# A graph layer and eight experts on one core: when the fifth expert's weights come back, and the order of the slots at the seam

## The edit

Expert 4's two halves are requested inside layer two by the slot loop, instead of in one piece behind it. The other six halves go out in the order W1 of 5, W2 of 5, W1 of 6, W1 of 7, W2 of 6, W2 of 7, and there are two semaphores: the first unit's first product waits for the four W1 halves, the second unit's for the four W2 halves as well. `wr` moves behind the room that GELU's output takes, so that the first GELU waits for the last `x2` and not for the last logits. Half of the last-but-one block's logits and all of the last block's move behind the split of the second unit; ScalarE's last copy of layer two moves behind the first affine step. The choice, the counts and all later steps of the late list move one or two units later, and the late list becomes ready in unit 16 instead of 15.

```diff
     w = sb("_w", [P, KF, D], fp32)
-    wr = sb("_wr", [P, EXPERTS, D], fp32)
     agg = sb("_agg", [P, 2, D], fp32)
...
     x = sb("_x", [P, 2, D], fp32)
+    assert nc.sbuf_base == k.first_at + HB * PAIR * 4
+    wr = sb("_wr", [P, EXPERTS, D], fp32)
     pre = sb("_pre", [P, 2, D], fp32)
...
     x2_out, xn_out = ([sem(f"_{n}_out{q}") for q in range(2)] for n in ("x2", "xn"))
-    w_back, b2_in, row_free, late_gates = (sem("_" + n) for n in ("w_back", "b2_in", "row_free", "late_gates"))
+    up_back, down_back, b2_in, row_free, late_gates = (
+        sem("_" + n) for n in ("up_back", "down_back", "b2_in", "row_free", "late_gates"))
     two = Part()
-    two.x2_out, two.xn_out, two.w_back, two.b2_in, two.late_gates, two.listed = x2_out, xn_out, w_back, b2_in, late_gates, listed
+    two.x2_out, two.xn_out, two.up_back, two.down_back = x2_out, xn_out, up_back, down_back
+    two.b2_in, two.late_gates, two.listed, two.x2_ready = b2_in, late_gates, listed, x2_ready
     two.take_used, two.logit, two.pre_ready, two.both_ready = take_used, logit, pre_ready, both_ready
...
     LOADS = 2 * EXPERTS
+    W_LAST = W_EVERY * (LOADS - 1) + 1
     OUT = 2 * (EXPERTS - HELD)
...
             sp.dma_start(b1_rows, k.io["L0_ffn_b1"].rearrange("e (c p) -> (e c) p", p=P)).then_inc(small_in, 16)
+        def load_half(e, m):
+
+            n = 2 * W_COLS
+            sp.dma_start(k.w[:, e if e <= HELD else e + W_GAP, m].rearrange("p h n -> p (h n)"),
+                         k.w_parts[e - HELD][:, m * n:(m + 1) * n]).then_inc(down_back if m else up_back, 16)
+
         def next_adj(o, m):
...
                         next_adj(o, m)
+                if slot == max(hots_at(o, EARLY_TURNS) + 5, o.done[W_LAST] + 1):
+                    sp.wait_ge(w_out, 16 * OUT)
+                    sp.wait_ge(listed, 1)
+                    load_half(HELD, 1)
+                if slot == max(hots_at(o, EARLY_TURNS) + 5, o.done[W_LAST] + 3):
+                    sp.wait_ge(w_lo, LOADS)
+                    load_half(HELD, 0)
                 for i in range(BLOCKS):
...
         program(order)
-        def load_back(e):
-
-            place = e if e <= HELD else e + W_GAP
-            sp.dma_start(k.w[:, place].rearrange("p m h n -> p (m h n)"), k.w_parts[e - HELD]).then_inc(w_back, 16)
-
-        def load_half(e, m):
-
-            n = 2 * W_COLS
-            sp.dma_start(k.w[:, e + W_GAP, m].rearrange("p h n -> p (h n)"),
-                         k.w_parts[e - HELD][:, m * n:(m + 1) * n]).then_inc(w_back, 16)
-        sp.wait_ge(w_out, 16 * OUT)
-        sp.wait_ge(w_lo, LOADS)
-        sp.wait_ge(listed, 1)
-        load_back(HELD)
         sp.wait_ge(summed, BLOCKS - 1)
-        for i in range(2 * (EXPERTS - HELD - 1)):
-            sp.wait_ge(row_free, i + 1)
-            load_half(HELD + 1 + i // 2, i % 2)
+        for rows_free, e, m in ((1, 5, 0), (2, 5, 1), (3, 6, 0), (5, 7, 0), (5, 6, 1), (6, 7, 1)):
+            sp.wait_ge(row_free, rows_free)
+            load_half(e, m)
         sp.wait_ge(summed, BLOCKS)
...
                                     ALU.mult).then_inc(xn_ready, 1)
-        def logits(o, i):
+        def logits(o, i, experts=range(EXPERTS)):
             dve.wait_ge(xn_ready, i + 1)
...
                 dve.wait_ge(logit, i)
-            for e in range(EXPERTS):
+            for e in experts:
                 out = junk[:, e, :] if e < EXPERTS - 2 else pre[:, e % 2, :]
...
                                                      accum_out=k.logits[:, o.blocks[i], e:e + 1])
-            dot.then_inc(logit, 1)
+            if experts[-1] == EXPERTS - 1:
+                dot.then_inc(logit, 1)
         def low_weights(i):
...
             nc.vector.scalar_tensor_tensor(lo, raw[:], SCALE, hi, ALU.mult, ALU.subtract).then_inc(w_lo, 1)
-        def choose_two(o, n):
+        def first_choice(o, n):
             a, e = begins[n], TOP_ENDS[n]
...
             link(nc.vector.tensor_tensor(k.logits[:, bs, :], k.logits[:, bs, :], bc(br[:, None, :], full), ALU.add))
-            for c in range(2):
-                src = k.logits[:, bs, :] if c == 0 else rest[:, 0:m, :]
-                link(nc.vector.tensor_reduce(best[:, c, 0:m], src, AX.X, ALU.max))
-                link(nc.vector.tensor_tensor(inner[:, 0:m, :], src, bc(best[:, c, 0:m, None], full), ALU.is_equal))
-                link(nc.vector.tensor_tensor(inner[:, 0:m, :], inner[:, 0:m, :], bc(back[:, None, :], full), ALU.mult))
-                link(nc.vector.tensor_reduce(pick[:, 0:m], inner[:, 0:m, :], AX.X, ALU.min))
-                link(nc.vector.tensor_tensor(k.hot[:, c, bs, :], bc(back[:, None, :], full), bc(pick[:, 0:m, None], full),
-                                             ALU.is_equal))
-                if c == 0:
-                    link(nc.vector.scalar_tensor_tensor(rest[:, 0:m, :], k.hot[:, 0, bs, :], -3e38, k.logits[:, bs, :],
-                                                        ALU.mult, ALU.add))
+            highest(o, n, 0, k.logits[:, bs, :])
+            link(nc.vector.scalar_tensor_tensor(rest[:, 0:m, :], k.hot[:, 0, bs, :], -3e38, k.logits[:, bs, :], ALU.mult, ALU.add))
+
+        def highest(o, n, c, src):
+
+            a, e = begins[n], TOP_ENDS[n]
+            m, bs = e - a, slice(a, e)
+            full = [P, m, EXPERTS]
+            link(nc.vector.tensor_reduce(best[:, c, 0:m], src, AX.X, ALU.max))
+            link(nc.vector.tensor_tensor(inner[:, 0:m, :], src, bc(best[:, c, 0:m, None], full), ALU.is_equal))
+            link(nc.vector.tensor_tensor(inner[:, 0:m, :], inner[:, 0:m, :], bc(back[:, None, :], full), ALU.mult))
+            link(nc.vector.tensor_reduce(pick[:, 0:m], inner[:, 0:m, :], AX.X, ALU.min))
+            link(nc.vector.tensor_tensor(k.hot[:, c, bs, :], bc(back[:, None, :], full), bc(pick[:, 0:m, None], full), ALU.is_equal))
+
+        def second_choice(o, n):
+
+            a, e = begins[n], TOP_ENDS[n]
+            m, bs = e - a, slice(a, e)
+            highest(o, n, 1, rest[:, 0:m, :])
             nc.vector.tensor_tensor(gap[:, 0:m], best[:, 1, 0:m], best[:, 0, 0:m], ALU.subtract).then_inc(gap_ready, 1)
...
                 for i in places(o.product, slot - 2):
-                    score(i)
+                    if i < BLOCKS - 2:
+                        score(i)
+                    else:
+                        logits(o, i, range(EXPERTS // 2))
                 for n in range(EARLY_GROUPS):
                     if slot == o.product[last_of(o, n)] + 2:
-                        choose_two(o, n)
+                        first_choice(o, n)
+                        second_choice(o, n)
                     if slot == o.product[last_of(o, n)] + 4:
...
             assert hots_at(o, EARLY_TURNS) + 3 < o.done[-1] - 6
-            two.activate_last, two.score_last = (lambda: activate(BLOCKS - 1)), (lambda: score(BLOCKS - 1))
-            two.choose_last, two.weigh_last = (lambda: choose_two(o, EARLY_GROUPS)), (lambda: weigh(o, EARLY_GROUPS))
+            two.activate_last, two.score_last = (lambda: activate(BLOCKS - 1)), (lambda: logits(o, BLOCKS - 1))
+            two.score_rest = lambda: logits(o, BLOCKS - 2, range(EXPERTS // 2, EXPERTS))
+            two.choose_first, two.choose_second = (lambda: first_choice(o, EARLY_GROUPS)), (lambda: second_choice(o, EARLY_GROUPS))
+            two.weigh_last = lambda: weigh(o, EARLY_GROUPS)
         program(order)
...
                 eng.wait_ge(units_listed, 1)
-            turn(n, n == 0, False, n < early_turns - 1)
+            turn(n, n == 0, False, True)
         with eng.Fori(early_turns, PAIR_TURNS - 1) as n:
...
     def late_turns(u):
-        return [t for t in (2 * (u - 6), 2 * (u - 6) + 1) if 0 <= t < LATE_TURNS]
+        return [t for t in (2 * (u - 7), 2 * (u - 7) + 1) if 0 <= t < LATE_TURNS]
     def blocks_of(t):
...
                 hold_waits(k, nc.gpsimd, 1 + m)
-                gathers(m, early_rows if early else k.xn_rows)
+                gathers(m, early_rows if early and n < early_turns - 1 else k.xn_rows)
                 if first and m == 1:
...
                     additions(n, m - 1, not (first and m == 1))
-                if first and m == 2:
+                if early and n == 1 and m == 2:
                     two.gates_of_last()
...
         def list_sums(u):
-            if u == 1:
+            if u == 3:
                 pe.wait_ge(two.both_ready, len(TOP_ENDS))
...
                                  stop=True).then_inc(summed, 1)
-            if u == 2:
+            if u == 4:
                 pe.wait_ge(tot_copied, 1)
...
                 if first and m == 0:
-                    pe.wait_ge(two.w_back, 16 * (2 * (EXPERTS - HELD) - 1))
+                    pe.wait_ge(two.up_back, 16 * (EXPERTS - HELD))
                 if first and m == 1:
                     pe.wait_ge(two.pre_ready, BLOCKS)
+                    pe.wait_ge(two.down_back, 16 * (EXPERTS - HELD))
                 first_product(n, m, ex[m + 1], not (first and m == 0))
...
```

(30 more changed lines are left out.)

## The computation

```
x = x + relu(gcn(relu(gcn(layernorm(x), W1, b1)), W2, b2))     # 6250 nodes of 256, 206250 edges
xn = layernorm(x)                                              # the experts' input
logits = xhat @ Wr + br                                        # 8 experts, two are chosen per token
h = gelu((xn * ln_g[e] + ln_b[e]) @ W1[e] + b1[e])             # 256 -> 1024
y = h @ W2[e] + b2[e]                                          # 1024 -> 256
x = x + sum over the two chosen experts of weight * y
```

## Where the time went without the edit

| what | value |
|---|---|
| median of 3 runs | 1916.79 us (1913.49 to 1916.87) |
| profiled execution: time, span | 1918.23 us, 1916.7 us |
| busy share PE, DVE, ACT, POOL | 95%, 69%, 38%, 59% |
| stretch 1265 to 1283 us: PE busy, granted clock, DMA share | 17.45 of 18.00 us, 1.00, 0.70 |
| stretch 1283 to 1302 us: the same | 3.14 of 19.00 us, 0.68, 1.01 |
| stretch 1302 to 1312 us: the same | 10.00 of 10.00 us, 0.76, 0.21 |
| `w<-w_parts`, issued on SP's queue | 1 of 2048 KB, 6 of 1024 KB |

### Profiler output for the unedited kernel

One profiled execution on the slowest core, in us unless ns is written; L12 is line 12 of the kernel. 1 busy time (PEld: TensorE's weight loads), 2 busy tenths in 40 slices (PEclk: granted clock), 3 DMA queues, 4 the chain that ended last, 5 costly groups with the idle time before them and its releaser, 6 DMA issues.

```text
span 1916.7 us, 39952 instructions
## 1 busy us (share of the span) xinstructions
PE 1824.0 (95%) x13349; PEld 1187.9 (62%) x13350; DVE 1331.3 (69%) x3372; ACT 737.3 (38%) x1727; POOL 1129.9 (59%) x1183
## 2 busy tenths in 40 slices
PE   6699999999999999999999999988999999999995
PEld 4555555555555544544544444547888999999984
DVE  7986777777767743666685767767987767666663
ACT  6754454444444430121111112114455444444442
POOL 5247777666677726666677676523655555555541
PEclk9899999999999999999999999998999999999998
DMA  8465555555555557878988777773332332233221
GB/s 284 154 237 178 187 184 185 198 195 187 182 195 187 186 185 260 291 269 282 320 267 300 256 255 255 237 276 102 51 55 47 51 52 47 47 50 48 51 35 19
DMA packets 120598, 327.95 MB, mean 171 GB/s; under 512 B 20240, under 2 KB 72208, under 8 KB 113136
## 3 DMA queue, kind: packets, MB, share of 16 engines
q0 software_dynamic: 57696, 140.18, 27.0%
q1 hardware_dynamic: 48624, 172.73, 25.1%
q10 hardware_dynamic: 14112, 12.85, 2.0%
HBM read 213.15 MB, written 112.53 MB: 170 GB/s over the span
## 4 chain that ended last, share of the span: by engine, by line
PE 54%; DMA 3%; DVE 3%; POOL 1%; issue 1%; ACT 0%; ACTq 0%; DVEq 0%; POOLq 0%
PE rp_bank L2041 17%; PE rp_bank L2757 13%; PE rp_bank L2776 13%; PE rp_bank L2059 3%; PE rp_bank L2079 2%; PE rp_bank L2849 2%; DMA r_took<-rows_d,take_src 2%; PE rp_bank L2864 1%; PE rp_bank L2741 1%; DMA w<-w_parts 1%; DVE r_junk L2248 1%; DMA r_raw<-in_L_ffn_W_dram 1%; PE rp_bank L2069 1%; POOL r_took L1933 0%; PE rp_bank L2790 0%
## 5 line engine op out<-in xcount | busy, mean ns | idle before, releaser
L1014 PE MATMUL mp_o<-rows,m_counts 128*128 128x512 f16 x1960 | 485.5, 378 | 3.9 <-ACT m_counts L1140 3.9
L657 POOL DMA_INDIRECT m_x_even<-rows_d,take_src x311 | 373.8, 1202 | 165.8 <-PE mp_x L1027 115.8
L2041 PE MATMUL rp_bank<-rows,adj_ring 128*128 128x512 f16 x1960 | 457.4, 381 | 4.9 <-PEq L188 4.9
L1933 POOL DMA_INDIRECT r_took<-rows_d,take_src x311 | 327.3, 1052 | 174.4 <-PE rp_bank L2059 112.5
L1140 ACT ACTIVATE m_counts<-mp 128x490 f16<-128x490 f32 (+4 forms) x544 | 291.4, 559 | 313.6 <-PE mp L1043 306.4
L2041 PEld LDWEIGHTS rp_bank<-rows,adj_ring 128*128 128x128 f16 x1960 | 191.2, 98 | 220.7 <-issue 9.2
L891 DVE TENSOR_TENSOR m_oh_lane<-lane_b,m_edge_lane 128x1920 f16<-128x1920 bf16 x171 | 197.8, 1157 | 147.0 <-PE mp L1043 145.0
L1014 PEld LDWEIGHTS mp_o<-rows,m_counts 128*128 128x128 f16 x1960 | 181.0, 97 | 179.3 <-issue 10.7
L2757 PE MATMUL rp_bank<-f_xt,w 128*128 128x256 f16 x2304 | 261.8, 274 | 13.4 <-DMA w<-w_parts 13.4
L2776 PE MATMUL rp_bank<-w,f_hh 128*128 x2304 | 259.8, 273 | 0.0
L2757 PEld LDWEIGHTS rp_bank<-f_xt,w 128*128 x2304 | 226.5, 98 | 40.4 <-issue 13.7
(11 more groups left out here) (344 smaller groups left out, 1985.3 us busy)
## 6 DMA issues: line engine op xcount, KB each, us to landing
adj<-m_counts SPq DMA_DIRECT2D x40, 1568.0 KB, 5.9
adj_ring<-adj SPq DMA_DIRECT2D x40, 800.0 KB, 5.4
adj_ring<-adj SPq DMA_DIRECT2D x40, 768.0 KB, 4.9
r_raw<-in_L_ffn_W_dram POOLq DMA_DIRECT2D x16, 1024.0 KB, 8.9
w_parts<-r_parts POOLq DMA_DIRECT2D x8, 1024.0 KB, 6.6
rows<-in_x_turned_dram SPq DMA_DIRECT2D x7, 896.0 KB, 5.9
rows_d<-rows SPq DMA_DIRECT2D x7, 896.0 KB, 5.2
rows_d<-rows SPq DMA_DIRECT2D x49, 128.0 KB
```

What stands on the lines that cost most here:

```text
L657: pool.indirect_dma_start(out=took[:, r, :], out_offset=None, in_=k.rows_d[0], in_offset=bass.IndirectOffsetOnAxis(ap=k.take_src[:, i:i + ...
L1014: mm = nc.tensor.matmul(ps_o[q], counts[:, q, s, :], k.rows[0][:, s, :], start=i == 0, stop=i == BLOCKS - 1)
L1933: pool.indirect_dma_start(out=took[:, r, :], out_offset=None, in_=k.rows_d[1], in_offset=bass.IndirectOffsetOnAxis(ap=k.take_src[:, i:i + ...
L2041: mm = nc.tensor.matmul(ps_o[b % 2], adj[:, m % ADJ_RING, at:at + P], rows[:, s, :], start=s == 0, stop=s == BLOCKS - 1)
```

## Measured

New time over old: 0.9937, so faster.

The changed kernel takes 1905.02 us (median of 4 runs, 1902.27 to 1905.66) against 1916.83 us, a ratio of 0.9937 with a 95% interval of 0.9923 to 0.9951: 11.8 us less. Its profiled execution took 1905.19 us with a span of 1903.6 us.

What follows compares the result with a forecast made beforehand. The prediction took TensorE to be bound by the expert weights' transfer at the seam. An earlier start of 13 us, plus 1 for a faster product, minus 1 at the second wait, saved 13 us: 1903.5 us, range 1899.5 to 1909.

Steps and rivals of the forecast that it cites:

- TensorE is bound by a transfer at the seam: Between layer two and the experts: TensorE sat idle 13.4 us until the eight megabytes of expert weights had landed.
- Two megabytes out of the stretch, two behind the first product: 13 us: Experts' first product: four megabytes ahead of it instead of eight, so it starts near 1288.9 us, some 13 us earlier.
- the price of a megabyte: Weight transfer at the seam: 27 us for eight megabytes, or about 3.4 us for each megabyte.
- The split is no limit: VectorE's split of the first unit ended at 1288.7 us already and moves earlier, so the transfer stays the later.
- The second wait costs a microsecond at most: Wait for the W2 halves, one unit later: six megabytes land at 1295.7 us, about when a product has ended.
- Half of 2.4 us of slow matmuls comes back: First expert product: 7.82 us after the long idle time against 5.40 for the next; perhaps half of 2.4 us returns.
- The later list of tokens fits into slack: Late-token list, one unit (10.8 us) later: slack of gathers and results ring, 1482.8 to 1491.4 us, takes nearly all.
- The strongest way to the other side: Only two megabytes count (6.8 us saved) and the late list stalls TensorE 10.8 us: 1921 us; chance of slower 0.03.

## Looking back

### Why the prediction was right, and where its size was off

**The main cause.** The time fell because four of eight megabytes of expert weights no longer stand ahead of the experts' first product. That product started 18.65 us after the first expert transposes before the change and 8.64 us after; TensorE's wait for the weights fell from 13.4 to 4.4 us. With the transfers of the change alone, in the old order of the slots on VectorE and ScalarE, the seam (first expert transposes to the first second product) was 21.55 us, with the whole change 21.10, before it 31.98. With the new slots and the old transfers it was 32.23 us, and the kernel took 1915.73 us, 0.9989 of the time before (0.9975 to 1.0004). Both parts of the transfers count: with the fifth expert's 2 MB requested late again the first product started 4.1 us later than in the changed kernel, and with one wait for W1 and W2, which puts the 2 MB of W2 of the seventh and eighth expert back ahead of it, 5.5 us later.

**"TensorE is bound by a transfer at the seam."** Right. The wait of 13.4 us for the weights was the one long wait of the stretch before, and its shortening is the gain.

**"Two megabytes out of the stretch, two behind the first product: 13 us."** The forecast moved the start of the first product by four megabytes at 3.4 us each. The mechanism was right and the size too large: 10.0 us at the start of the first product. The forecast put it at 1288.9 us; it came at 1291.12, and as its layer two had ended 0.8 us earlier than before, that is 3 us late. The failed term is the price of a megabyte. It was taken as the whole transfer over the eight megabytes, 27 us / 8 = 3.4 us, but the engines moved other data in those 27 us, and that stays. Two answers of the DMA view show it, from the first late weight request to the start of the first product: the kernel before, 1274.8 to 1301.9 us, then the changed kernel, 1274.0 to 1291.1 us (the first line counts all packets; q1 is the queue of SP, q0 that of GpSimd, q10 that of ScalarE: packets, MB, share of 16 engines).

```profile
DMA packets 2321, 10.74 MB, mean 396 GB/s; under 512 B 291, under 2 KB 1187, under 8 KB 1319
...
q1 hardware_dynamic: 1259, 9.37, 84.5%
q10 hardware_dynamic: 864, 0.79, 8.3%
q0 software_dynamic: 196, 0.56, 5.8%
```

```profile
DMA packets 1713, 6.49 MB, mean 379 GB/s; under 512 B 249, under 2 KB 927, under 8 KB 1092
...
q1 hardware_dynamic: 840, 5.21, 76.9%
q0 software_dynamic: 256, 0.70, 12.4%
q10 hardware_dynamic: 616, 0.56, 9.4%
```

Before, 10.74 MB went by until the product could start, after the change 6.49: the difference of 4.25 MB is the four halves (each 128 x 4096 x 2 bytes = 1.05 MB). The other 2.3 MB, gathers, x, stores and what of later requests had already begun, were there both times. The difference at the mean rate of 396 GB/s is 10.7 us, against 10.0 measured, or 2.5 us for each half. The kernels that moved halves give 2.0 to 2.7: 2.0 us each for the fifth expert's two, 2.7 each for the two W2 halves put back, 2.6 for a W2 half moved behind the W1 halves. The completion marks that each request leaves in the trace, counted off by sixteens, say where the rest of the 3.4 went: the start is slow, and then the halves land some 2.8 us apart. In the changed kernel the first late half landed 8.2 us after its request and the last W1 half, three halves on, 8.8 us behind it; in the kernel before the first request, of two halves, took 9.8 us and the other six halves 17.2 us more, 2.6 to 3.3 us apart. The two sums differ by the 10.0 us measured. The Trainium skill, "DMA: Bandwidth & Descriptors", section "Issuing engines are not separate DMA queues", says that transfers issued from ScalarE, SyncE and GpSimd all run on the same 16 engines and interleave; the trace agrees, with 76.9%, 9.4% and 12.4% of the engines' time on the three queues while the weights came in.

**Was the last W1 half requested too late, or slowed by what came behind it?** Neither. With 1 MB less ahead of it the product started 2.6 us earlier, though that half was requested no earlier (2.0 us ahead of the first expert transposes in both kernels). With everything behind it held back until the W1 halves had landed the product started after 8.94 us, no earlier than the 8.64 of the changed kernel. (The engines were less busy there in the last 4.7 us of the wait, with a share of 0.72; why the half came no sooner for that stays open.) The Trainium skill, same page, section "Queues, rings and completion order", says that each engine takes a queue's descriptors in ring order but that completion is not first-in first-out for an issuing engine. The 0.3 us between those two starts agree with the first part; no run here shows the second.

**"The split is no limit."** The forecast had VectorE's split of the first unit's tokens end ahead of the weights. Right: it ended at 1286.5 us, and TensorE was ready 1.0 us earlier than before, of which nothing came through, as the weights landed later.

**"The second wait costs a microsecond at most."** The W2 halves are awaited one unit later. Right: the wait left no gap, as the last W2 half landed at 1296.4 us and the product that needs it started at 1298.34. It is close, though: with all W1 halves requested ahead of all W2 halves the last W2 half landed later in the seam, and a gap of 2.5 us stood in front of that product.

**"Half of 2.4 us of slow matmuls comes back."** The first product had taken 2.4 us longer than the next, and the forecast gave 1 us for it. Nearly: the first product took 6.95 us instead of 7.82, 0.9 us less. The granted clock shows why it is no more. Stretches of the kernel before (the wait, then the product's first part), with the stretch, PE, PEld, DVE, ACT and POOL busy, granted clock, DMA share and GB/s:

```profile
1288.50:1301.90 13.40, 0.00 (x0) 0.00 (x0) 6.38 (x29) 2.14 (x7) 3.76 (x13) 0.55 1.02 422
1301.90:1305.80 3.90, 3.87 (x19) 2.70 (x20) 0.00 (x0) 0.95 (x1) 2.21 (x4) 0.50 0.51 169
```

The same of the changed kernel, and the rest of the product:

```profile
1286.70:1291.10 4.40, 0.00 (x0) 0.00 (x0) 2.28 (x9) 1.96 (x7) 0.00 (x0) 0.98 1.02 425
1291.10:1294.50 3.40, 3.38 (x17) 2.48 (x18) 3.26 (x17) 0.66 (x2) 0.00 (x0) 0.53 1.01 417
1294.50:1298.00 3.50, 3.50 (x34) 3.15 (x33) 3.43 (x15) 3.22 (x7) 2.61 (x9) 1.00 0.77 314
```

In the changed kernel the clock was still 0.98 of full (2.4 GHz) in the idle 4.4 us and was at about half (1.2 GHz) in the first 3.4 us of the product, so the shorter wait did not spare it the drop. With the W1 halves all first, the wait was 1.8 us, the clock stayed at 1.00, and the product took 5.43 us; its first part:

```profile
1297.30:1300.00 2.70, 2.67 (x25) 2.38 (x26) 1.16 (x5) 1.59 (x6) 0.00 (x0) 1.00 1.02 428
```

The length of this one wait does not settle it: with the transfers alone the wait was 2.9 us, shorter than the changed kernel's 4.4, yet the clock was 0.70 in it and 0.50 in the first 4.0 us of the product, which took 7.89 us.

**"The later list of tokens fits into slack."** The forecast had the list of the late tokens come one unit (10.8 us) later at next to no cost. The cost was right: from the first second product to the start of the last one TensorE took 576.16 us against 576.06 before. The reason was misread. The forecast took the room of GpSimd's gathers and of the ring of results for 8.6 us, from the list at 1482.8 us to an addition issued at 1491.4. But in the kernel before GpSimd had issued another addition at 1483.30 and taken the list itself at 1484.49, 1.65 us after it came. In the changed kernel it stood idle for 8.6 us. That this idle time did not reach TensorE is measured; how much room was left is not, so on this term the forecast was right in part by luck.

**Why the timed gain is 11.8 us and the seam 10.9.** The seam gives 10.9 in the profiled executions. Their spans differ by 13.1 us. Of the rest, 0.8 us lie ahead of the experts; the experts began anywhere between 1281.6 and 1291.3 us in the eight profiled executions, so 0.8 us there is not told from scatter. The other 1.5 us lie behind the start of the last product, where the program's last stretch was 1.2 us shorter (15.0 instead of 16.2 us from the issue of the last addition to the end). That one went with the new slots, not with the transfers: it was 16.0 us with the transfers alone and 14.8 with the slots alone. Its cause stays open. In time, the transfers alone saved 8.4 us (0.9940 to 0.9970 of the time before) and the whole change 11.8 (0.9923 to 0.9951); the intervals overlap.

**Where it was lucky.** The sum was 13 us for the earlier start, 1 for the faster product, 1 lost at the second wait. It came out as 10.0, 0.9 and nothing, 10.9 together; part of what brought the timed gain to 11.8 was no term of the forecast. The strongest way to the other side that it named (only two megabytes count, 6.8 us, and the late list stalls TensorE for a unit) is excluded by the 10.0 us and by the 576.16 us.

### What to carry to other kernels

When a wait for a transfer ends with the last byte of a busy queue, sort the queue by first use and split the wait, and price a megabyte by how far apart the pieces land once the queue runs, not by the length of the transfer divided by its bytes: the quotient charges the slow start and the other traffic of the stretch to the bytes that are moved (3.4 us here, where pieces landed 2.8 us apart and 2.0 to 2.7 were gained). An engine that is made ready earlier in front of a transfer only waits longer (14.7 instead of 13.4 us with the new slots alone). Go on along the queue until the next wait shows: with one more half behind, the first product came 2.6 us earlier and the seam got only 1.5 us shorter, as the wait for the W2 halves became 2.5 us. Before counting on slack of an engine, find the first instruction that needs the thing (here a copy 1.65 us behind the list, not the addition 8.6 us behind it).

### What the runs showed beyond that

- The last stretch, from the issue of the last addition to the end of the program, took 16.2 and 16.0 us in the two kernels with the old slots, and 14.7 to 15.0 in the six with the new ones. The compute engines had ended by then. The cause was not tried.
- At a DMA share of 1.00 to 1.04 the engines moved 407 to 434 GB/s in the stretches at the seam. In the first 1.7 us of the six late requests it was 261 to 298 GB/s at shares of 0.8 and above. The last of eight gathers of single rows were issued in these microseconds (1267.29 to 1276.38 us); whether they are the reason was not tried. The lines of busy share and rate of the DMA view of the changed kernel, 1274.0 to 1291.1 us, in 40 equal slices:

```profile
DMA  8999769999999999989999999999999999999999
GB/s 298 272 263 261 175 220 390 340 366 340 371 385 349 384 391 379 336 359 413 398 416 398 465 410 446 381 455 407 426 407 395 460 422 419 422 426 436 422 410 462
```
